# Loading x transposed and spreading the normalisation's token factors by DMA, in a float32 AdaLN block

### What is the reference?

```python
mod = (_silu(L0_c) @ L0_wmod).reshape(16, 6, 1, -1)
sa, ca, ga, sb, cb, gb = ...                       # gates kept at least 0.25 from zero
h = _layernorm(x, axis=-1) * (1 + ca) + sa         # the first normalisation
q, k, v = h @ Wq, h @ Wk, h @ Wv                   # 16 heads of 16, rotary on q and k
attn = _lightning_attn(q, k, v, slopes)            # linear attention with decay
x = x + ga * (_rms_norm(attn, rms_w) @ Wo)
h = _layernorm(x, axis=-1) * (1 + cb) + sb
base = h @ weight.T
w = softmax(h @ router_w.T), its two largest, normalised
x = x + gb * (base + 2.0 * sum over experts of w * (h @ A.T) @ B.T)
```

### What was edited?

For batches 0 to 2 nothing changes but the order. For batches 3 to 15 ("4 to 16" when counted from one) the host also gives x transposed, and each such batch is loaded a second time in that form, channels on the partitions. 1/sigma and -mean/sigma of the 256 tokens are stored to memory as one row (both1, 128 partitions x 4 values) and loaded back to all 128 partitions. GpSimd multiplies the transposed x by the first, VectorE adds the second, and ScalarE modulates the result from SBUF, where it read PSUM before. The transposes of xn on TensorE and the normalising of ScalarE fall away for these batches. The transposed x and the rows lie in the space of wqkv and wo_in, which are free once their split parts are made. The PSUM banks are dealt out anew, and all five engines have new orders; out_proj runs three batches behind in place of two, and the experts' stages eight to ten behind in place of seven to nine.

```diff
+NTE = 3
+def loaded_transposed(b):
+    return NTE <= b < NB
...
-BANKS = {0: [("WO", -2), ("KV1", 1), ("T1", 3)],
-         1: [("TQ0", 1), ("F2", -8)],
-         2: [("T4", -7), ("TQ1", 1), ("QK1", 2)],
-         3: [("SC0", 0), ("SS", -1), ("QK0", 2)],
-         4: [("SC1", 0), ("T5", -8), ("KV0", 1)],
-         5: [("SC2", 0), ("F1", -7)],
-         6: [("SC3", 0), ("O0", 0)],
-         7: [("V", 1), ("O1", 0)]}
+BANKS = {0: [("KV0", 0), ("T4", -7), ("V", 1)],
+         1: [("WO", -3), ("SS", -2), ("QK0", 1)],
+         2: [("TQ0", 0), ("T1", 2), ("F2", -9)],
+         3: [("TQ1", 0), ("QK1", 1)],
+         4: [("T5", -9), ("KV1", 0), ("SC0", 0)],
+         5: [("F1", -8), ("SC1", 0)],
+         6: [("O0", -1), ("SC2", 0)],
+         7: [("O1", -1), ("SC3", 0)]}
...
+        both1 = two("both1_", [P, 2, NT])
+        rstd1, rstd2 = [t[:, 0] for t in both1], two("rstd2_", [P, NT])
+        nmr1, nmr2 = [t[:, 1] for t in both1], two("nmr2_", [P, NT])
+        after_wqkv = wqkv[:].rearrange("p k n -> p (k n)")
+        xT = [after_wqkv[:, p * NT * E:(p + 1) * NT * E].rearrange("p (k t) -> p k t", k=NH) for p in range(2)]
+        rows = [after_wqkv[:, 2 * NT * E:3 * NT * E], wo_in[:].rearrange("p k n -> p (k n)")]
...
+            def load_transposed(b):
+                if b < NTE + 2:
+                    sp.wait_ge(S["w_lo"], 2)
+                else:
+                    sp.wait_ge(S["rows_scaled"], b - NTE - 1)
+                sp.dma_start(xT[b % 2], a["xT"][b]).then_inc(S[f"xT_loaded{b % 2}"], 16)
+            def store_rows(b):
+                sp.wait_ge(S["nmr1_done"], b + 1)
+                sp.dma_start(rows_dram[b].rearrange("(k t p) -> p k t", k=2, t=NT), both1[b % 2][:], ...)
+            def load_rows(b):
+                sp.wait_ge(S[f"rows_stored{b % 2}"], 16 * ((b - NTE) // 2 + 1))
+                if b < NTE + 2:
+                    sp.wait_ge(S["w_lo"], 2)
+                    sp.wait_ge(S["wo_scaled"], 1)
+                else:
+                    sp.wait_ge(S["rows_added"], b - NTE - 1)
+                sp.dma_start(rows[b % 2], rows_dram[b].partition_broadcast(P))...
...
+            load_transposed(3)
+            load_transposed(4)
+            store_rows(3)
+            load_rows(3)
             store_gates()
             spread_values(0)
...
             def t1(b):
-                if not on(b):
+                if not 0 <= b < NTE:
                     return
...
             for i in range(2, 12):
-                scores(i)
-                values(i + 1)
-                t4(i - 7)
-                lora_b(i - 9)
-                out_proj(i - 2)
-                t5(i - 8)
-                f1(i - 7)
-                t2(i + 1)
-                inter(i)
-                kv(i + 1)
-                sum_squares(i - 1)
-                pv(i, 0)
-                pv(i, 1)
-                project(i + 2, 0)
-                t1(i + 3)
-                base(i - 8)
-                project(i + 2, 1)
+                out_proj(i - 3)
+                lora_b(i - 10)
+                t5(i - 9)
+                f1(i - 8)
+                t2(i)
+                inter(i - 1)
+                kv(i)
+                sum_squares(i - 2)
+                pv(i - 1, 0)
+                pv(i - 1, 1)
+                project(i + 1, 0)
+                t4(i - 7)
+                project(i + 1, 1)
+                base(i - 9)
+                scores(i)
+                values(i + 1)
...
             def h_full(b):
-                act.wait_ge(S["t1_ps"], b + 1)
+                if b < NTE:
+                    act.wait_ge(S["t1_ps"], b + 1)
+                else:
+                    act.wait_ge(S["rows_added"], b - NTE + 1)
...
+                src = bank("T1") if b < NTE else xn[b % 2][:].rearrange("p k t -> p (k t)")
+                modulate(src, hT[b % 2], b, SA, CA).then_inc(S["hT_done"], 1)
...
+            def scale_rows(b):
+                pool.wait_ge(S[f"xT_loaded{p}"], 16 * n)
+                pool.wait_ge(S[f"rows_loaded{p}"], 16 * n)
+                pool.wait_ge(S["hT_done"], b - 1)
+                pool.tensor_tensor(xn[p][:], xT[p], rows[p][:, 0:NT * P].unsqueeze(1).broadcast_to([P, NH, NT * P]),
+                                   ALU.mult).then_inc(S["rows_scaled"], 1)
...
+            def add_rows(b):
+                dve.wait_ge(S["rows_scaled"], b - NTE + 1)
+                dve.tensor_tensor(xn[p][:], xn[p][:], rows[p][:, NT * P:].unsqueeze(1).broadcast_to([P, NH, NT * P]),
+                                  ALU.add).then_inc(S["rows_added"], 1)
```

More of the change, by code:

```diff
@@ L77, in previous_use @@
             i -= 1
-        if on(i + order[n][1]):
+        if on(i + order[n][1]) and not (order[n][0] == "T1" and i + order[n][1] >= NTE):
             return order[n][0], i + order[n][1]
@@ L248, in _ @@
                 load(b)
+            def load_transposed(b):
+                if not loaded_transposed(b):
+                    return
+                if b < NTE + 2:
[4 more added lines that the diff above has]
+            def store_rows(b):
+                if not loaded_transposed(b):
+                    return
+                sp.wait_ge(S["nmr1_done"], b + 1)
+                sp.dma_start(rows_dram[b].rearrange("(k t p) -> p k t", k=2, t=NT), both1[b % 2][:], allow_slow_non_contiguous=True).then_inc(S[f"rows_stored{b % 2}"], 16)
+            def load_rows(b):
+                if not loaded_transposed(b):
+                    return
+                sp.wait_ge(S[f"rows_stored{b % 2}"], 16 * ((b - NTE) // 2 + 1))
[4 more added lines that the diff above has]
+                    sp.wait_ge(S["rows_added"], b - NTE - 1)
+                sp.dma_start(rows[b % 2], rows_dram[b].partition_broadcast(P)).then_inc(S[f"rows_loaded{b % 2}"], 16)
             def attention_gate(b):
@@ L294, in _ @@
             load(8)
-            spread_values(1)
-            load(9)
-            attention_gate(0)
+            store_rows(4)
             for i in range(2, 12):
[L300 to L304, removed]
-            store(2)
-            experts_gate(5)
[L308 to L313, removed]
+                spread_values(i - 1)
+                load(i + 7)
+                store_rows(i + 3)
+                attention_gate(i - 2)
+                load_rows(i + 2)
+                store(i - 11)
+                experts_gate(i - 8)
+                load_transposed(i + 3)
+            load_rows(14)
+            store(1)
+            spread_values(11)
+            store_rows(15)
+            load_rows(15)
+            load_transposed(15)
+            attention_gate(10)
+            store(2)
+            spread_values(12)
+            experts_gate(4)
+            store(3)
+            attention_gate(11)
+            attention_gate(12)
+            spread_values(13)
+            store(4)
+            experts_gate(5)
+            attention_gate(13)
             spread_values(14)
-            attention_gate(13)
             experts_gate(6)
+            spread_values(15)
             experts_gate(7)
+            attention_gate(14)
             store(5)
-            spread_values(15)
             experts_gate(8)
-            attention_gate(14)
+            store(6)
             attention_gate(15)
-            store(6)
             experts_gate(9)
@@ L616, in _ @@
             gates()
+            t1(1)
+            project(0, 1)
             project(0, 0)
-            project(0, 1)
-            t1(1)
+            values(0)
             second_shifts()
-            values(0)
+            t2(0)
             second_scales()
-            t2(0)
+            kv(0)
             project(1, 0)
+            scores(0)
+            project(1, 1)
+            t1(2)
             values(1)
[L626 to L629, removed]
@@ L670, in _ @@
-                t1(i + 3)
-                base(i - 8)
-                project(i + 2, 1)
+            lora_b(2)
+            out_proj(9)
+            t5(3)
+            f1(4)
+            t2(12)
+            inter(11)
+            kv(12)
+            sum_squares(10)
+            pv(11, 0)
+            pv(11, 1)
+            project(13, 0)
+            base(3)
+            project(13, 1)
             lora_b(3)
+            t4(5)
             scores(12)
-            t4(5)
+            out_proj(10)
@@ L974, in _ @@
             qk_evac(0)
-            norm1(2)
-            values_evac(1)
+            same_head(0)
+            moments1(5)
             plain_dims(1, 0)
[L978 to L982, removed]
             h_full(2)
             h_high(2)
+            values_evac(1)
+            plain_dims(1, 1)
+            values_by_head(1)
+            square(0)
+            a_high(0)
             qk_evac(1)
-            norm1(4)
@@ L987, in _ @@
-            a_high(0)
-            square(0)
+            moments1(6)
             same_head(1)
+            h_full(3)
             plain_dims(2, 0)
-            h_full(3)
             h_high(3)
             plain_dims(2, 1)
[L994 to L1003, removed]
```

(199 more changed lines are left out.)

391 lines of the change are left out of this document (167 added, 224 removed), and 1 row of the table S.

### What did one profiled run look like?

One profiled execution on the slowest core, in us unless ns is written; L12 is line 12 of the kernel. 1 busy time (PEld: TensorE's weight loads), 2 busy tenths in 40 slices (PEclk: granted clock), 3 DMA queues, 4 the chain that ended last, 5 costly groups with the idle time before them and its releaser, 6 DMA issues.

```text
span 259.8 us, 11466 instructions
## 1 busy us (share of the span) xinstructions
PE 246.5 (95%) x4392; PEld 218.8 (84%) x4392; DVE 202.7 (78%) x679; ACT 195.2 (75%) x482; POOL 178.9 (69%) x235
## 2 busy tenths in 40 slices
PE   0999898999999999999999999999999999999994
PEld 0678687879898898989898989898999989999883
DVE  2588885978788797989697887866878779898683
ACT  2549987878888899999787887769778594684730
POOL 3189573759577796969495967758195648888873
PEclk9999999999999999999999999999999999999999
DMA  6990423031230313202020120214131031222342
GB/s 227 381 314 9 115 73 82 30 98 33 77 90 17 103 33 97 64 26 63 3 62 25 41 84 3 75 50 140 30 85 44 4 102 54 71 88 80 110 134 83
DMA packets 25381, 21.43 MB, mean 82 GB/s; under 512 B 2528, under 2 KB 24160, under 8 KB 25328
## 3 DMA queue, kind: packets, MB, share of 16 engines
q1 hardware_dynamic: 24768, 19.99, 25.9%
q10 hardware_dynamic: 560, 0.72, 0.9%
HBM read 12.28 MB, written 4.23 MB: 64 GB/s over the span
## 4 chain that ended last, share of the span: by engine, by line
PE 90%; DVE 3%; DMA 2%; issue 2%; ACT 2%; POOL 0%; SPq 0%; DVEq 0%; ACTq 0%; POOLq 0%
PE ps L347 56%; PE ps L350 22%; PE ps L449 5%; PE ps L407 3%; PE ps L562 3%; DMA X<-in_x 2%; PE ps L528 1%; DVE up L1603 1%; DVE pT L1464 0%; ACT q_m L908 0%; ACT xn L810 0%; DVE stat L1374 0%; DVE X L1876 0%; POOL rstd L1139 0%; ACT vk L893 0%
## 5 line engine op out<-in xcount | busy, mean ns | idle before, releaser
L1157 POOL TENSOR_TENSOR qk<-rotc,rots 128x256 f32<-128x256 f32 x32 | 23.9, 751 | 39.0 <-DVE rots L1419 39.0
L347 PE MATMUL ps<-wqkv_hi,hThi 128*128 128x512 f32 (+1 forms) x128 | 47.4, 370 | 0.1
L347 PE MATMUL ps<-wqkv_hi,hTlo 128*128 128x512 f32 (+1 forms) x128 | 43.3, 338 | 0.0
L347 PE MATMUL ps<-wqkv_lo,hThi 128*128 128x512 f32 (+1 forms) x128 | 43.3, 338 | 0.0
L1464 DVE TENSOR_TENSOR pT<-ps,dmask 128x1024 f32<-128x1024 f32 x32 | 37.7, 1220 | 6.6 <-PE ps L347 6.6
L1139 POOL TENSOR_TENSOR rstd<-ve,half 128x2 f32<-128x2 f32 x32 | 23.4, 730 | 8.8 <-ACT neg L793 6.7
L347 PEld LDWEIGHTS ps<-wqkv_hi,hThi 128*128 128x128 f32 x128 | 24.2, 189 | 5.9 <-issue 2.3
L1416 DVE TENSOR_TENSOR rotc<-ps,small 128x256 f32<-128x256 f32 x32 | 13.5, 422 | 17.6 <-PE ps L347 17.4
L347 PEld LDWEIGHTS ps<-wqkv_hi,hTlo 128*128 128x128 f32 x128 | 24.1, 188 | 2.9
L1220 POOL TENSOR_TENSOR X<-X,up 128x512 f32<-128x512 f32 x15 | 19.3, 1287 | 9.5 <-DVE up L1603 9.5
L347 PEld LDWEIGHTS ps<-wqkv_lo,hThi 128*128 128x128 f32 x128 | 24.3, 190 | 1.6
(11 more groups left out here) (115 smaller groups left out, 783.0 us busy)
## 6 DMA issues: line engine op xcount, KB each, us to landing
X<-in_x SPq DMA_DIRECT2D x16, 256.0 KB, 4.5
vx<-v SPq DMA_DIRECT2D x64, 64.0 KB, 2.1
out<-X SPq DMA_DIRECT2D x15, 256.0 KB, 2.5
gate_a<-gates_dram SPq DMA_DIRECT2D x16, 128.0 KB, 3.7
gate_b<-gates_dram SPq DMA_DIRECT2D x16, 128.0 KB, 3.4
wmod<-in_wmod SPq DMA_DIRECT2D x2, 512.0 KB, 6.8
wqkv<-in_wqkv SPq DMA_DIRECT2D x1, 768.0 KB, 7.3
wmod<-in_wmod ACTq DMA_DIRECT2D x1, 512.0 KB, 4.0
```

What stands on the lines that cost most here:

```text
L347: return pe.matmul(out, lhsT, rhs, start=start, stop=stop)
L1157: pool.tensor_tensor(qk[t][b % 2][:, :, :, 0:8].rearrange("p w h d -> p (w h) d"), rotc[t][:], rots[t][:], ALU.add).then_inc(S[f"rotadd{t} ...
```

### How long did it take before?

| | |
|---|---|
| time, median of 3 runs | 261.56 us (261.05 to 261.82) |
| the profiled execution | 261.58 us, span 259.8 us |
| TensorE busy | 246.5 us (95%), 4392 matmuls |
| VectorE busy | 202.7 us (78%) |
| ScalarE busy | 195.2 us (75%) |
| GpSimd busy | 178.9 us (69%) |
| chain that ended last | PE 90%, DVE 3%, DMA 2%, issue 2%, ACT 2% |
| moved by DMA | 21.43 MB, mean 82 GB/s |

### Faster or slower?

New time over old: 1.240, so slower.

The kernel after takes 324.99 us (median of 4 executions, 322.64 to 332.27), the kernel before 261.33 us: a ratio of 1.240, 95% interval 1.231 to 1.248. The change costs 63.7 us where 4.5 us were to be gained.

What follows compares the result with a forecast made beforehand. The prediction took TensorE as the bound: 13 x 0.35 = 4.5 us of transposes off 261.56 us gave 257.0 us, with a possible further gain and new waits taken to cancel. Range 253.5 to 261.0 us.

Steps and rivals of the forecast that it cites:

- TensorE bounds the kernel, and the four transposes of a batch occupy 0.35 us of it, 4.5 us in all.: Transposes of x on TensorE, the bound: 0.35 us of issue a batch, 4.5 us back over 13 batches.
- the later start of the matmul behind them: TensorE, start behind the transposes: 0.21 us where the next takes 0.11; about 0.1 us a batch, part may go.
- GpSimd gains 17 us, VectorE 9, ScalarE loses 16, and none of them becomes the bound.: Work moved between engines: GpSimd busy about 196 us, VectorE 212, both under TensorE; ScalarE relieved by 16 us.
- The added transfers, about 0.5 MB a batch, fit where the DMA engines are busy for 0.17 of the time.: DMA engines: busy for 0.17 of the time, they have room for about 0.5 MB more a batch.
- A few new waits cancel with the part of the gain that was left out.: Waits from the new orders cancel the part of about 0.1 us a batch that may go too.
- The way to a slower kernel that it named: Factors' trip through memory, GpSimd and VectorE before hT: 0.6 us wait a batch, 7.8 us, about 264.5; slower 0.13.

### Why was the prediction wrong?

The main cause is the store of the token factors. Each batch's 1/sigma and -mean/sigma, 2 KB in all, are written to memory as 512 pieces of 4 bytes, side by side, gathered from 128 partitions. The first two such stores were done 8.4 and 10.5 us after their issue, and in that run loads from memory were late (7.0 us in the median for those of x against 4.5), and some packets of instructions too (up to 6.8 us against 1.6). With this store alone added to the kernel before, for constant data and with nobody waiting for it, the time went from 261.3 to 298.3 us. With the whole change but the same 2 KB written as one packet it was 267.7 us, and with 128 packets of 16 bytes 265.2 us, in place of 325.0. With the same 512 pieces of 4 bytes written 512 bytes apart, alone in the kernel before, it was 261.5 us.

- **TensorE bounds the kernel, and the four transposes of a batch occupy 0.35 us of it, 4.5 us in all.** Right, and a little low. With the transposes of the 13 batches made twice the kernel took 266.9 us, 5.6 us more, or 0.43 us a batch; the later start of the matmul behind them, which the prediction named and left open, belongs to their price.
- **GpSimd gains 17 us, VectorE 9, ScalarE loses 16, and none of them becomes the bound.** Right in what it needed: GpSimd is busy for 199.7 us and VectorE for 214.0, forecast 196 and 212; the product takes 1.28 us as forecast, the sum 0.80 us, not 0.68. ScalarE lost only 10 us. With the factors stored in 16-byte packets, where the loop runs unhindered, the fullest of the three between 100 and 140 us is VectorE with 35.4 us of 40.
- **The added transfers, about 0.5 MB a batch, fit where the DMA engines are busy for 0.17 of the time.** This step failed. It was reckoned by bytes, and the store of the factors had no price in it. The large reads do fit: with the store as one packet the transposed load lands in 4.4 us. The store of 2 KB, too small for the sum to see, was the expensive one, and its cost isn't in the DMA engines' time: its packets count 9 ns each. The same 512 packets of 4 bytes written 512 bytes apart cost nothing (261.5 us), so the cost comes of many single-word writes to the same small piece of memory. By what mechanism they hold the rest up is not shown. The Trainium skill, DMA: Bandwidth & Descriptors (its first table, the row on the minimum transfer for line rate), says that below 512 bytes a transfer isn't at line rate and a read-modify-write is done. By that alone both placements should be slow; the measurement decides that small size is not enough. The same page, in Back-pressure in remote DMA, says of another path, between cores: "Stalled writes stall the source SDMA engine's other queues too." The case looks alike, as packets of the instruction queue, another than the store's, took up to 6.8 us with the stores alone added. That it is the same mechanism no run here shows.
- **A few new waits cancel with the part of the gain that was left out.** Too small. It let a wait enter only through an engine's order. What entered was time in which TensorE waited for nothing that the profile shows, most likely for its instructions: 35.1 us against 0.6 before, once for 4.05 us in the middle of an output projection. Behind that came the clock: between 100 and 140 us the granted clock is 0.83, and TensorE is busy for 18.4 us longer in all with less work. Pause and clock together make the 64.7 us: 46.3 us more idle, 18.4 us more busy. The Trainium skill, TensorE: Matmul & The Clock Gate (Part 1), says that the throttled state is the default and that activity releases it. The trace agrees: the clock was 1.00 throughout with TensorE busy for 95% of the span, and 0.911 with 82%.
- **The way to a slower kernel that it named, the factors' round trip and a wait of 0.6 us a batch, 264.5 us.** It looked at the right piece, the way through memory, but took it for a delay of hT alone, the modulated input of the projections. (Its sum comes to 264.8 us: 257.0 and 7.8.) With the store made cheap in 16-byte packets the round trip stays and the kernel takes 265.2 us. That this is so near is luck: in that run no wait for hT stands in the list of TensorE's waits, the loop is faster than before by 0.5 us a batch, and the loss lies at the start and near the end. What makes 325 us is the store's effect on everything else.

What is left once the store is cheap, 3.9 us more than before where 5.6 us less was to be had, is only partly explained. In the kernel with 16-byte packets the gain arrives in the loop: from the scores of batch 2 to those of batch 11 it takes 105.4 us, before 109.9, so 0.50 us a batch. It is lost outside: TensorE is idle for 20.8 us of the span in place of 13.3. Most of that is the start, where TensorE is busy for 5.0 us less between 10 and 60 us and its clock is 0.93 from 35 to 60 us. A smaller part is a wait of 1.7 us at 197.8 us with a clock of 0.78 to 0.88 around and behind it, whose cause is open. With the first batch's values spread ahead of the loads that held them up, the wait of 3.1 us for them vanished, a wait of 2.25 us for the rotation came in its place, and the time was 264.1 us, which is no gain clear of noise. Which of the new orders costs the rest was not tried.

### What carries over to other kernels?

Price a transfer by its pieces and by where they land, not by its bytes alone: a store that gathers one word from each partition into a contiguous row is hundreds of writes to a few hundred bytes, and in this kernel it delayed loads and instructions, even when nobody waited for it. 128 pieces of 16 bytes were cheap, and so were single words set 512 bytes apart; try the store alone in the kernel as it stands, which takes one run. And when a busy engine shows "issue" waits between matmuls that depend on nothing, look at what disturbs its instruction loads, in the DMA queue that the page calls instruction.

### What did the runs show of the hardware that was not expected?

- 13 stores of 512 x 4 bytes into 2 KB each cost 37.0 us although nobody waited; the same 512 words 512 bytes apart cost nothing that could be measured (261.5 against 261.3 us), and 128 x 16 bytes into the same 2 KB landed in 3.7 us in the median. The profile shows these packets with 9 ns each in all three cases, so it doesn't show their cost where it arises.
- Their effect outlasts the packets: two 16 KB instruction packets, of a kind that took 1.0 us in the median and 1.6 us at most in the kernel before, took 3.5 and 3.7 us three to seven microseconds after the last 4-byte packet had been counted, with the DMA engines otherwise idle.
- TensorE stood for 4.05 us in the middle of an output projection with no semaphore to wait for, and ran at a granted clock of 0.50 behind it (0.21 us between starts in place of 0.12). A 16 KB packet in the instruction queue had taken 6.8 us just before.
